# Expert layer: inner features on partitions straight from TensorE, with copied first-layer weights as the stationary operand

## What was changed

TensorE now multiplies with blocks of w1 stationary and the transposed rows moving, so that the inner features come out on partitions. The stationary blocks lie at fixed addresses: ScalarE copies the chunk's w1 (128x1024) into one of two buffers ahead of it (`take_w1`). The bias becomes a value for each partition (`b1_col`), and ScalarE adds it in the relu instruction, two of 128x128 for a chunk. `hidden_bias` on VectorE, `turn_hidden` on TensorE and the broadcast load of b1 are gone; b1, b2 and gamma have a semaphore each. The order of ScalarE's step, the PSUM banks of the beta products and the place of `key_i` change too.

```diff
-            sp.dma_start(b1_row, b1.partition_broadcast(P)).then_inc(ffn_rows_in, 16)
+            sp.dma_start(b1_col[:], b1).then_inc(b1_in, 16)      # earlier in the program
...
-            sp.dma_start(b2_row, b2.partition_broadcast(P)).then_inc(ffn_rows_in, 16)
-            sp.dma_start(gamma_row, ffn_gamma.partition_broadcast(P)).then_inc(ffn_rows_in, 16)
+            sp.dma_start(b2_row, b2.partition_broadcast(P)).then_inc(b2_in, 16)
+            sp.dma_start(gamma_row, ffn_gamma.partition_broadcast(P)).then_inc(gamma_in, 16)
...
             def hidden(j, b, free):
-                e = expert_of(j)
+                pe.wait_ge(w1_taken, j + 1)
                 pe.wait_ge(xs_T, j + 1)
-                if free is not None:
-                    pe.wait_ge(hid_sb, free)
-                for k in range(DC):
-                    last = mm(ps[:, b, 0:F], xsT[:, b, k, :], w1_sb[:, bass.ds(e * (DC * F) + k * F, F)],
-                              start=(k == 0), stop=(k == DC - 1))
-                last.then_inc(hid_ps, 1)
-
-            def turn_hidden(j, b, free):
-                pe.wait_ge(hid_sb, j + 1)
                 if free is not None:
                     pe.wait_ge(hidT_sb, free)
                 for c in range(FC):
-                    last = nc.tensor.transpose(ps[:, 6 + b, c * P:(c + 1) * P], hb[:, b, c * P:(c + 1) * P], ident[:])
-                last.then_inc(hidT_ps, 1)
+                    for k in range(DC):
+                        last = mm(ps[:, b, c * P:(c + 1) * P], w1_now[b][:, k * F + c * P:k * F + (c + 1) * P],
+                                  xsT[:, b, k, :], start=(k == 0), stop=(k == DC - 1))
+                last.then_inc(hid_ps, 1)
...
             def hidden_out(j, b, free):
-                act.wait_ge(hidT_ps, j + 1)
+                e = act.value_load(chunk_e[0:1, bass.ds(j, 1)], min_val=0, max_val=NE - 1)
+                act.wait_ge(hid_ps, j + 1)
                 if free is not None:
                     act.wait_ge(y_ps, free)
-                nc.scalar.activation(hbT[:, b], ps[:, 6 + b, 0:F].rearrange("p (c n) -> p c n", c=FC),
-                                     ACT.Relu).then_inc(hidT_sb, 1)
+                for c in range(FC):
+                    last = nc.scalar.activation(hbT[:, b, c, :], ps[:, b, c * P:(c + 1) * P], ACT.Relu,
+                                                bias=b1_col[:, bass.ds(e * FC + c, 1)])
+                last.then_inc(hidT_sb, 1)
...
-            def step(n, u, more=True):
-                if more:
+            def take_w1(j, b, free):
+                e = act.value_load(chunk_e[0:1, bass.ds(j, 1)], min_val=0, max_val=NE - 1)
+                if free is not None:
+                    act.wait_ge(hid_ps, free)
+                evac(w1_now[b], w1_sb[:, bass.ds(e * (DC * F), DC * F)]).then_inc(w1_taken, 1)
+
+            def step(n, u, more=2):
+                hidden_out(n + u, u % 2, n + (u - 1))
+                if more > 0:
                     tokens_out(n + (u + 1), 1 - u % 2, n + u)
-                hidden_out(n + u, u % 2, n + (u - 1))
+                if more > 1:
+                    take_w1(n + (u + 2), u % 2, n + (u + 1))
                 root(n + (u - 1), 1 - u % 2)
...
-            def hidden_bias(j, b, free):
-                e = dve.value_load(chunk_e[0:1, bass.ds(j, 1)], min_val=0, max_val=NE - 1)
-                dve.wait_ge(hid_ps, j + 1)
-                if free is not None:
-                    dve.wait_ge(hidT_ps, free)
-                v.tensor_tensor(hb[:, b, :], ps[:, b, 0:F], b1_row[:, bass.ds(e * F, F)], ALU.add).then_inc(hid_sb, 1)
```

More of the change, by code:

```diff
@@ L45, in gnn_moe_kernel @@
     AHEAD = 2
-    BETA_BANKS = (5, 6, 1, 2, 7, 3, 1, 2, 7, 3, 7, 3)
+    BETA_BANKS = (5, 6, 1, 2, 7, 3, 6, 7, 6, 7, 6, 7)
     GC = 4
@@ L117, in gnn_moe_kernel @@
         assert (XR + TR) * D == DC * (PJ + D)
-        b1_row = at(AH + NE * FC * D, NE * F)
+        w1_now = [at(AH + NE * FC * D + k * DC * F, DC * F) for k in range(2)]
         b2_row = at(AH + NE * FC * D + NE * F, NE * D)
@@ L126, in gnn_moe_kernel @@
         assert 9 * D + NB * P <= NB * D and NB * D + DC * D <= NE * DC * F
-        assert AH + NE * FC * D + NE * F + 2 * NE * D <= AN + NB * D
+        assert 2 * DC * F == NE * F and AH + NE * FC * D + NE * F + 2 * NE * D <= AN + NB * D
         counts = sb("counts", [P, NB, N], U16)
@@ L165, in gnn_moe_kernel @@
         xsT = work[:, 2048:3072].rearrange("p (b c n) -> p b c n", b=2, c=DC)
-        hb = work[:, 3072:3072 + 2 * F].rearrange("p (b f) -> p b f", b=2)
         hbT = work[:, 3584:3584 + 2 * F].rearrange("p (b c n) -> p b c n", b=2, c=FC)
@@ L203, in gnn_moe_kernel @@
         iota_p = sb("iota_p", [P, 1])
-        key_i = sb("key_i", [P, 48], I32)
+        key_i = work[:, 256:304].bitcast(I32)
         first_key = sb("first_key", [P, 48])
@@ L243, in gnn_moe_kernel @@
         gate_r = work_r[:, 4096 + N:4096 + N + NB * 4 * NE].rearrange("p (b k e) -> p b k e", b=NB, k=4)
+        b1_col = sb("b1_col", [P, NE * FC])
         beta_sb = sb("beta_sb", [4 * NE, D])
@@ L283, in gnn_moe_kernel @@
         w2_in = sem("w2_in")
-        ffn_rows_in = sem("ffn_rows_in")
+        b1_in = sem("b1_in")
+        b2_in = sem("b2_in")
+        gamma_in = sem("gamma_in")
         l1w_in = sem("l1w_in")
@@ L364, in gnn_moe_kernel @@
         xs_T = sem("xs_T")
+        w1_taken = sem("w1_taken")
         hid_ps = sem("hid_ps")
-        hid_sb = sem("hid_sb")
-        hidT_ps = sem("hidT_ps")
         hidT_sb = sem("hidT_sb")
@@ L494, in _ @@
             pool.iota(iota_i[:], pattern=[[1, P]], base=0, channel_multiplier=0).then_inc(consts_ready, 1)
-            pool.iota(key_i[:], pattern=[[0, 3], [1, 16]], base=-32, channel_multiplier=0).then_inc(consts_ready, 1)
+            pool.iota(key_i, pattern=[[0, 3], [1, 16]], base=-32, channel_multiplier=0).then_inc(consts_ready, 1)
             pool.iota(iota_pi[:], pattern=[[1, 1]], base=0, channel_multiplier=1).then_inc(consts_ready, 1)
@@ L512, in scale @@
                 e = pool.value_load(chunk_e[0:1, j:j + 1], min_val=0, max_val=NE - 1)
+                if j == 0:
+                    pool.wait_ge(gamma_in, 16)
                 pool.wait_ge(yu_ready, j + 1)
@@ L523, in _ @@
                 if j == 0:
-                    pool.wait_ge(ffn_rows_in, 48)
+                    pool.wait_ge(b2_in, 16)
                 if j >= 2:
@@ L804, in _ @@
             gate_beta(0, 6)
-            pe.wait_ge(w1_in, 48)
             pe.wait_ge(w2_in, 16)
@@ L854, in expert_step @@
                 expert_out(n + (u - 1), 1 - u % 2, n + (u - 2) if u > 1 else None)
-                turn_hidden(n + u, u % 2, n + (u - 1))
             turn_tokens(0, 0, 0, None)
             hidden(0, 0, None)
-            gate_beta(6, 10)
-            pe.wait_ge(beta_read, 2)
+            gate_beta(6, 8)
+            pe.wait_ge(beta_read, 1)
             turn_tokens(1, 1, 0, None)
-            turn_hidden(0, 0, None)
+            gate_beta(8, 10)
+            hidden(1, 1, None)
             gate_beta(10, NB)
-            pe.wait_ge(beta_read, 8)
-            hidden(1, 1, None)
             turn_tokens(2, 2, 0, 1)
             expert_out(0, 0, None)
-            pe.wait_ge(beta_read, NB)
-            turn_hidden(1, 1, None)
             expert_step(0, 2, 0)
@@ L1077, in root @@
                 nc.scalar.activation(e_mv[:, b, 3:4], e_mv[:, b, 2:3], ACT.Sqrt).then_inc(sd_ready, 1)
-            def step(n, u, more=True):
-                if more:
+            def take_w1(j, b, free):
[6 more added lines that the diff above has]
+                if more > 0:
                     tokens_out(n + (u + 1), 1 - u % 2, n + u)
-                hidden_out(n + u, u % 2, n + (u - 1))
+                if more > 1:
+                    take_w1(n + (u + 2), u % 2, n + (u + 1))
                 root(n + (u - 1), 1 - u % 2)
+            act.wait_ge(tok_ready, 1)
+            act.wait_ge(w1_in, 48)
+            for j in range(2):
+                take_w1(j, j, None)
             act.wait_ge(slot_ps, 1)
@@ L1091, in _ @@
             tokens_out(0, 0, None)
+            act.wait_ge(b1_in, 16)
+            hidden_out(0, 0, None)
             tokens_out(1, 1, None)
-            hidden_out(0, 0, None)
-            step(0, 1)
+            take_w1(2, 0, 1)
+            hidden_out(1, 1, None)
+            tokens_out(2, 0, 1)
+            take_w1(3, 1, 2)
+            root(0, 0)
             step(0, 2)
@@ L1098, in _ @@
                 step(2 * i, 4)
-            step(NCH - 5, 3)
-            step(NCH - 5, 4, more=False)
+            step(NCH - 5, 3, more=1)
+            step(NCH - 5, 4, more=0)
             root(NCH - 1, 0)
@@ L1208, in _ @@
             v.tensor_copy(iota_f[:], iota_i[:])
-            v.tensor_copy(first_key[:], key_i[:])
+            v.tensor_copy(first_key[:], key_i)
             v.memset(one_f[:], 1.0)
@@ L1521, in scaled @@
                                 ALU.subtract, ALU.mult).then_inc(yu_ready, 1)
-            dve.wait_ge(ffn_rows_in, 48)
```

(8 more changed lines are left out.)

## The program it belongs to

```python
for e in range(E):                      # E = 8, inner width 256
    h = jax.nn.relu(xf @ w1[e] + b1[e]) @ w2[e] + b2[e]
    y = _layernorm(xf + h, gamma[e], beta[e])
    w = jnp.sum(jnp.where(idx == e, gates, 0.0), axis=-1)
    out = out + w[:, None] * y
```

## The kernel as it stood

| what | value |
|---|---|
| median of 3 runs | 815.58 us (815.06 to 817.87) |
| profiled execution, its own time | 816.16 us |
| span in the profile | 814.3 us |
| TensorE matmul busy | 707.2 us, 87% |
| VectorE busy | 480.8 us, 59% |
| ScalarE busy | 275.8 us, 34% |
| GpSimd busy | 143.4 us, 18% |

### One profiled run, no edit

How to read it: one execution, slowest core, us unless ns; L and a number is a source line. 1 busy time by engine, 2 the same in 40 slices (tenths; PEclk the granted TensorE clock), 3 DMA queues, 4 the chain that set the end, 5 groups by cost and what they waited for, 6 DMA issues and landing times.

```text
span 814.3 us, 10700 instructions
## 1 busy us (share of the span) xinstructions
PE 707.2 (87%) x3108; PEld 404.3 (50%) x3109; DVE 480.8 (59%) x1249; ACT 275.8 (34%) x350; POOL 143.4 (18%) x135
## 2 busy tenths in 40 slices
PE   3899888887999999999995599999990799999980
PEld 2573323332445456666664366566650444666660
DVE  4219999997881222232145557777773782376876
ACT  4429888881113112121221122222220443123310
POOL 5000000000000000000000157777755700000000
PEclk9978999999999999999997589999996799999995
DMA  8500000002100000000018924333425810000102
GB/s 315 207 0 1 2 1 1 1 1 105 52 0 27 0 1 27 27 10 18 27 39 275 406 69 129 109 124 103 127 71 180 274 47 0 2 1 0 53 1 103
DMA packets 29582, 59.69 MB, mean 73 GB/s; under 512 B 3457, under 2 KB 9473, under 8 KB 29154
## 3 DMA queue, kind: packets, MB, share of 16 engines
q1 hardware_dynamic: 23410, 41.53, 14.2%
q0 software_dynamic: 4400, 14.42, 5.9%
q10 hardware_dynamic: 1728, 3.15, 1.0%
HBM read 44.67 MB, written 14.42 MB: 73 GB/s over the span
## 4 chain that ended last, share of the span: by engine, by line
PE 63%; DVE 12%; issue 10%; DVEq 7%; DMA 4%; ACT 2%; SPq 1%
PE ps L722 6%; PE ps L826 6%; DVEq L1244 5%; PE ps L887 5%; PE ps L685 5%; PE ps L708 5%; PE ps L844 5%; PE ps L901 5%; PE ps L736 4%; PE ps L735 4%; PE ps L919 3%; PE ps L918 3%; DVE counts L1248 3%; PE ps L587 3%; DMA arena<-in_ffn_gamma_dram 2%
## 5 line engine op out<-in xcount | busy, mean ns | idle before, releaser
L984 ACT ACTIVATE arena<-arena,img_bias 128x1536 f32<-128x1536 f32 x72 | 111.3, 1573 | 17.4 <-PE ps L616 16.2
L507 POOL DMA_INDIRECT work<-tokens_dram,tok x24 | 23.7, 989 | 449.3 <-DVE tok L1476 443.8
L942 ACT ACTIVATE work_r<-counts 128x1536 fp32r<-128x1536 uint16 x24 | 35.5, 1483 | 132.8 <-PE ps L736 74.9
L628 PE MATMUL ps<-arena 128*128 128x288 bf16 x384 | 65.8, 294 | 16.0 <-DVE counts L1248 15.2
L826 PE MATMUL ps<-arena,work 128*128 x248 | 64.1, 404 | 6.6 <-issue 5.1
L628 PEld LDWEIGHTS ps<-arena 128*128 128x128 bf16 x384 | 30.8, 98 | 77.8 <-DVE arena L1238 36.9
L1238 DVE TENSOR_TENSOR arena<-arena,win 128x2304 bf16<-128x2304 int16 x48 | 64.9, 1351 | 0.0
L1417 DVE SCALAR_TENSOR_TENSOR arena<-ps,arena 128x512 f32<-128x512 f32 x12 | 8.3, 691 | 95.8 <-PE ps L736 95.8
L616 PE MATMUL ps<-arena,work 128*32 128x384 f32 x576 | 62.9, 510 | 0.3 <-DVE loose L1266 0.3
L735 PE MATMUL ps<-rows_hi,work_r 128*128 128x512 f32 x144 | 61.1, 424 | 0.0
L918 PE MATMUL ps<-rows_hi,work_r 128*128 128x512 f32 x144 | 60.5, 420 | 0.0
(11 more groups left out here) (240 smaller groups left out, 1114.0 us busy)
## 6 DMA issues: line engine op xcount, KB each, us to landing
expert_rows_dram<-work SPq DMA_DIRECT2D x31, 256.0 KB, 2.0
arena<-in_x_dram SPq DMA_DIRECT2D x6, 1024.0 KB, 8.3
arena<-in_w_dram SPq DMA_DIRECT2D x1, 4096.0 KB, 19.8
tokens_dram<-arena ACTq DMA_DIRECT2D x12, 256.0 KB, 2.0
out_dram<-arena SPq DMA_DIRECT2D x3, 1024.0 KB, 4.3
arena<-in_wim_dram SPq DMA_DIRECT2D x1, 2048.0 KB, 14.7
arena<-in_wap_dram SPq DMA_DIRECT2D x1, 2048.0 KB
arena<-in_w_dram SPq DMA_DIRECT2D x1, 2048.0 KB, 8.3
```

What stands on the lines that cost most here:

```text
L628: last = mm(ps[:, 2 + (q // GC) % 4, 0:WW], oh_lo[pair % 4][:, a, :, c], oh_win[pair % 4][:, a, :, c], start=(q % GC == 0), stop=(q % GC = ...
L984: nc.scalar.activation(tanh_t[u][:, m, :], node_proj[:, m, :], ACT.Tanh, bias=img_bias[:, m, bass.ds(r, 1)]).then_inc(tanh_sb, 1)
```

## Timing with the edit

New time over old: 0.9873, so faster.

| | before | after |
|---|---|---|
| median | 815.32 us (812.95 to 817.87, 4 runs) | 804.93 us (803.47 to 806.87, 4 runs) |
| ratio | 1 | 0.9873, 95% interval 0.9834 to 0.9913 |
| profiled execution, its own time | 816.16 us | 806.22 us |
| its span | 814.3 us | 804.3 us |
| list of rows for the experts is ready (VectorE's `tok`) | 455.52 us | 454.87 us |

The last three rows are starts of VectorE instructions in the two traces. They split the 10.0 us between the spans: 0.65 us had been won before the experts began, 24.44 - 22.43 = 2.0 us from the list to the first residual add, 133.91 - 127.94 = 5.97 us in the 30 steps from the first residual add to the last, and 200.43 - 199.06 = 1.4 us behind them.

What follows compares the result with a forecast made beforehand. It took TensorE as the bound before, and ScalarE's fixed order as limiting the gain to 4.30 us a chunk; 6.4 us over the chunks plus 1.6 us at the start took 815.6 to 807.6 us, range 799 to 816 us.

Steps and rivals of the forecast that it cites:

- The experts run at TensorE's pace, with VectorE close behind: Expert chunks before the change: TensorE sets the 4.53 us a chunk, with little between its products in the chain.
- 16 passes of 128 columns: TensorE's `hidden` product: 16 weight loads take 1.98 us, as long as the 1.99 us before, if they overlap the multiplying.
- the copy: ScalarE's copy of a chunk's w1, 1024 elements: about 1.03 us.
- a relu: ScalarE's relu of 128 elements with the bias, two a chunk: about 0.28 us each.
- the two register reads: ScalarE's register reads in each chunk: up to 1.0 us each, raising its work from 2.4 to 4.4 us.
- ScalarE's reads and copy: ScalarE's fixed order after the change, nearly a period long, keeps TensorE from its full gain: 4.30 us a chunk.
- The gain over the loop: Expert chunks: 0.23 us saved in each of some 28 chunks, 6.4 us in all.
- A gain of 1.6 us at the start: Start of the experts: only gamma's product waits for gamma, and 1 MB of b1 leaves the queue; 1.6 us saved.
- The feared way to a slower kernel: ScalarE's reads, copy and wait for statistics form a 4.7 us loop a chunk: 818.8 us; chance of slower 0.16.

## Afterwards

### Why the prediction was right in its time and wrong in its bound

The main cause: VectorE's own order of instructions set the pace of the experts before the change, and a register read stood in it. Before each bias add VectorE read the chunk's expert from memory, and sat idle about 0.98 us a chunk (21.5 us for 22 between 480 and 580 us). The change removed the read with the bias add. With that read alone taken out of the kernel before (every chunk then adds the bias of expert 0), and the bias add and the transposes left in, the 30 steps from the first residual add to the last fell from 133.91 to 128.13 us; after the whole change they take 127.94. That is 5.97 of the 10.0 us between the profiled spans, and without the read alone it was 5.78.

- "The experts run at TensorE's pace, with VectorE close behind" was wrong, and it is the step that failed. TensorE's busy rows filled the chain of waits, and I took that for the bound. With TensorE's own register read taken out of the kernel before, the 30 steps took 133.39 us, 0.5 less, and the kernel 815.60 us, 0.9997 of before (0.9974 to 1.0020). Of VectorE's 21.5 us ahead of the bias add the profile had put 10.1 on TensorE; in that run 1.4 were left there, and the 21.5 us stayed. With the two transposes put back on TensorE after the change, the 30 steps stayed at 127.96 us: they lay in TensorE's idle time.
- That 16 passes of 128 columns would cost TensorE what 8 of 256 did was right: 2.0 us busy a chunk against a forecast of 1.98.
- On ScalarE the copy was sized rightly (1.06 us, forecast 1.03), a relu too low (0.36 us by its mean, forecast 0.28), and the two register reads, put at up to 1.0 us each, far too high: 17.0/24 = 0.7 us a chunk stood idle under "issue" (no producer) ahead of the relu, and nothing ahead of the copy. I let ScalarE's reads and copy hold the period, the time from chunk to chunk, at 4.30 us. It is 4.31 us, and for another reason, so that the match is luck: with ScalarE's register read for the bias left out it stayed at 4.31. ScalarE waits 1.3 us a chunk for VectorE.
- What does hold it, the prediction did not see. VectorE gave up 1.4 us a chunk, 0.43 of bias and 0.98 of read, and the period fell by only 0.22 us. Its step of 128x1 that squares and multiplies now begins inside GpSimd's product by gamma, reads two tensors from SBUF, and ends when the product ends: 1,095 ns for 226. With that step and its neighbour written so that each reads one tensor, and the other factors come as one value for each partition, the same step took 0.27 us beside the same product and the 30 steps took 124.23 us. The Trainium skill, "SBUF — State Buffer", section "Who interferes with whom", says that a VectorE instruction with two SBUF inputs contends with a GpSimd instruction that reads SBUF, and one with a single input, outside the 2-port performance modes, doesn't; the trace agrees on both (1.10 us against 0.27 us, and 0.69 us for the statistics beside GpSimd).
- The gain over the loop, forecast at 6.4 us, came out at 5.97 us: by luck, the right size from a wrong limit.
- A gain of 1.6 us at the start was put down to the end of the wait for gamma and to 1 MB less of b1. A semaphore of its own for each of b1, b2 and gamma, as the only change, gave 0.9994 of before (0.9973 to 1.0015): in the kernel before, gamma landed at 470.02 us and TensorE had finished the first product at 469.90, so that the bias, which ran at 470.82, could have run at most 0.9 us sooner. The profiled pair does show 2.0 us less from the experts' list of rows to their first residual add (22.4 for 24.4), but between kernels with the same 30 steps that time differs more, 22.3 us without ScalarE's read for the bias and 27.0 us with the transposes put back, with TensorE's granted clock at 1.00 in the one and 0.50 in the other over 474 to 478 us. Whether the missing load of b1, or the new order of the start, pays there stays open; it wasn't tried alone.
- The feared way to a slower kernel, ScalarE's steps lining up into 4.7 us a chunk, did not come: ScalarE had time to spare.

So the forecast of 807.6 us was near the measured 804.93, and its range of 799 to 816 us held it, but by luck: the limits it was worked out from, TensorE before and ScalarE after, were not the ones. Of the 10.4 us between the medians the 30 steps explain 6.0. The rest is of the size by which such runs differ: two kernels with the same 30 steps as after the change, one with the transposes put back and one without ScalarE's read for the bias, both measured 0.9918 of before (0.989 to 0.995), beside 0.9873 (0.9834 to 0.9913).

### What to carry to other kernels

A chain of waits full of TensorE's rows doesn't show that TensorE sets the pace: look at each other engine's order for idle time ahead of an instruction that reads a register, and take that read out alone. The releaser that the profile names doesn't settle it: here half of VectorE's idle time at the read stood under TensorE's name. When an engine is given time back, ask what its next instruction will now run beside: a tiny VectorE step with two SBUF operands lasted until the end of the GpSimd product that it met. Compare a repeated stretch between two marks in the traces (here 30 steps, equal within 0.2 us) rather than whole times that differ by 0.3%.

### What the hardware showed that was not expected

- A VectorE step of 128x1 took 1.10 us where it took 0.23 us, without any more work, when it began 0.19 us after the start of GpSimd's product of 1.27 us. In the last two chunks of the same kernel, where it began 0.75 us behind the end of a product, it took 0.22 us. In the kernel before it began by turns 0.16 us before the product's end and 0.15 us behind it; taking 1.4 us a chunk off VectorE moved it into the product, and the period fell by 0.22 us.
- Rewriting it with both factors as values for each partition makes it 0.27 us beside the product, a little longer than the 0.23 us that the two-tensor form took in the kernel before.
